# A four-layer graph network: the first batch's query parts on VectorE, and their columns stored in another order

## The chip, the core and the metric

The kernel runs on one core of one Trainium2 chip. The metric is the device time of the core in microseconds (us), for one launch over all 16 batches. Of the kernel before there are three timed runs, and one more execution was taken with the hardware profiler; all rows below are of that one.

## The reference, cut to what matters

Each of 16 batches has 512 nodes with 128 features and a 512 x 512 adjacency matrix of integers. Four layers follow each other, and behind each stands a residual and a layer norm without weights:

```python
x = _layernorm(x + _L0_gnn_ref(x, adj, ...))   # 8-head attention over the neighbours, then an MLP
x = _layernorm(x + _L1_gnn_ref(x, adj, ...))   # 4-head graph attention
x = _layernorm(x + _L2_gnn_ref(x, adj, ...))   # scores (x * a) x^T, softmax, values
x = _layernorm(x + _L3_gnn_ref(x, adj, ...))   # the same with other weights
```

The change is about the start of layer 0, in which queries, keys and values are one and the same matrix:

```python
normed = layer_norm(x, gamma1, beta1)
qkv = normed.reshape(b_, n_, H, HD).transpose(0, 2, 1, 3)      # 8 heads of 16 columns
scores = jnp.einsum('bhqd,bhkd->bhqk', qkv, qkv) * scale
```

and about the last layer norm, which makes the output.

## The kernel before

Each engine runs its own program. `course()` gives one list of places in time, made from tables of numbers (`SCORES`, `WEIGHTS`, `WHEN_SP` and so on) that are shifted by `START[b]`, 14 units for each batch; an engine goes through the list and does the steps that it has at each place. So the order on each engine is fixed, several batches overlap, and semaphores alone decide when a step runs. All DMAs are issued by SyncE (SP), in one queue in its program's order.

Layer 0 of batch b begins as follows. SP loads x into `xin` (`load_x`). VectorE (DVE) takes the mean and the variance of each row (`ln1.stats`, lines 316 to 323). GpSimd (POOL) makes 1/sqrt(variance + eps) (`Norm.roots`, lines 325 to 337), scales the four row tiles into `qn` (`scale_here`, line 348, four instructions of 128x128), applies gamma and beta (`q_affine`, lines 571 and 575; the result goes to `VA`, the values), and splits the fp32 result into three bf16 parts h, m and l in `QP` (`q_part`, lines 564, 566 and 588: round, subtract, round, subtract, round). Only with the three parts do bf16 matmuls give fp32 scores.

SP then turns the parts over with DMA transposes (`turn_parts`, `qT<-QP`, four per batch), writes them to DRAM (`keep_parts`, `query_parts<-qT`), and loads them back twelve times (`stack`, line 449), six blocks of 16 partitions into `stL` and six into `stR`, 128 KB each, 1536 KB in all. One block holds for each of a head's 16 columns (a partition) the 8 heads with 512 nodes each. After `stack` of batch 0, SP issues 26 loads of constants, then the adjacency matrix of batch 1, the mask's transposes of batch 0 (`turn_mask`), the parts of batch 1 (`turn_parts`), and the rows of maxima of batch 0 (`max_rows`, `stR<-mT`, line 466), which the weights of batch 0 need (line 1093).

TensorE (PE) makes scores S from `stL` and `stR` (line 1066), DVE adds the bias and takes maxima (line 856), POOL splits the maxima (`split`), PE and ScalarE (ACT) turn them over, SP lays them into `stR`, and PE makes the scores again with the maxima and the mask added (lines 1093 and 1094), of which ACT takes the exponential (line 721). The order in DRAM is set by two lines:

```python
part = parts_dram[b % 2].rearrange("s (h d) n -> s d h n", d=D0)       # stack, reads
nc.dram_tensor("query_parts", (2, 3, P, N), bf16, kind="Internal")     # s parts, P columns, N nodes
```

The first of them reads 1 KB rows (512 nodes of bf16) that stand 16 KB apart. At the end of a batch, `ln_out` norms the result of the last layer: statistics on DVE, roots and four scalings (line 348, `xo<-OC`) on POOL, then `store` on SP (line 484).

Of the kernel before, what the change touches and what calls it, by code (L numbers as in the profile page):

```python
# [8 lines left out]
ALU = mybir.AluOpType  # L9
# [3 lines left out]
B, N, D = 16, 512, 128  # L13
# [196 lines left out]
def adj_resnorm_kernel(nc, x, adj, gamma1, beta1, gamma2, beta2, W1, b1, W2, b2, Wl1, WTl1, bl1, al1,  # L210
                       a2s, a3s, out):
    ctx = ExitStack()
    with ctx:  # L213
# [89 lines left out]
        class Norm:  # L303


            def __init__(self, name, roots=4):
# [7 lines left out]
                self.done = steps(name + "_done", NT)  # L314
# [30 lines left out]
            def scale_here(self, pool, b, src, dst):  # L345
                pool.wait_ge(self.root.sem, self.root.upto(b, 2))  # L346
                for t in range(NT):
                    pool.tensor_scalar(dst[:, t, :], src[:, t, :], self.mv[:, t, 0:1], self.rs[:, t:t + 1],  # L348
                                       ALU.subtract, ALU.mult).then_inc(self.done.sem, 1)

        ln2, lnf, ln_x2, ln_x3 = (Norm(name) for name in ("ln2", "lnf", "ln_x2", "ln_x3"))
        ln1, ln_out, ln_g = (Norm(name, roots=2) for name in ("ln1", "ln_out", "ln_g"))
# [21 lines left out]
        def heads(m):  # L374
            return m.rearrange("p t (h d) -> p t h d", h=H0)

# [25 lines left out]
        def ring(use, b):  # L402
            return T[T_RANK[use, b] % RING_T]

        @block.sync
        def _(sp):
# [34 lines left out]
            def stack(b):  # L441
# [4 lines left out]
                part = parts_dram[b % 2].rearrange("s (h d) n -> s d h n", d=D0)  # L446
# [35 lines left out]
            def store(b):  # L482
                sp.wait_ge(ln_out.done.sem, ln_out.done.upto(b, NT))
# [67 lines left out]
        def _(pool):  # L551
# [10 lines left out]
            def round_off(v, b, k, part, left, src):  # L562
                pool.wait_ge(v.sem, v.upto(b, k - 1))
                pool.tensor_copy(part, src).then_inc(v.sem, 1)
                pool.wait_ge(v.sem, v.upto(b, k))
                pool.tensor_tensor(left, src, part, ALU.subtract).then_inc(v.sem, 1)

            def q_affine(b):
                pool.wait_ge(s_qload, 16 * 2)
                pool.wait_ge(ln1.done.sem, ln1.done.upto(b, NT))  # L570
                pool.tensor_tensor(qn[:, :, :], qn[:, :, :], rows_of(g1b), ALU.mult).then_inc(q_v.sem, 1)
                pool.wait_ge(q_v.sem, q_v.upto(b, 1))
                if b >= 3:
                    pool.wait_ge(s_value, valued("A", H0 - 1, b - 3))
                pool.tensor_tensor(VA[b % 3][:, :, :, 0:D0], heads(qn[:, :, :]), heads(rows_of(be1b)),
                                   ALU.add).then_inc(q_v.sem, 1)

            def q_part(b, k):
# [707 lines left out]
```

## Time and profile before

| | us |
|---|---|
| median of 3 runs | 1351.73 |
| lowest and highest of them | 1350.11, 1352.77 |
| the profiled execution, its own time | 1350.57 |
| its span in the trace | 1348.8 |

The span reaches from the first to the last instruction of the trace; 1.8 us of the execution lie around it. In the trace PE is busy for 91% of the span, ACT for 78%, DVE for 77% and POOL for 47%. The mean granted clock of TensorE is 0.978 of full speed. A busy PE is not a PE at its peak, since matmuls are pipelined.

### The profile page before, as it was taken

To read this page: it belongs to the slowest core of one execution; us is meant where nothing else is said; L and a number is where in the kernel's file an instruction comes from. 1 tells how busy PE (TensorE), PEld (TensorE's weight loads), DVE (VectorE), ACT (ScalarE), POOL (GpSimd) and SP (SyncE) were. 2 spreads that over 40 slices of the span, in tenths; PEclk is the share of its full clock that TensorE was granted. 3 is DMA by queue.
4 is the path that set the end of the run, shared out by engine and by line. 5 is a ranking of instruction groups with operands and counts; after the bars stand their busy time and mean duration, and the time that the engine had idled before them with its cause. 6 is when DMAs were issued, how large, how long until landed. Compare 5 with 4: busy or idle time off the path is not lost. (4 is left out here: it accounts for less than half of the span.)

```text
span 1348.8 us, 27408 instructions
## 1 busy us (share of the span) xinstructions
PE 1232.8 (91%) x8884; PEld 734.8 (54%) x8974; DVE 1039.0 (77%) x2977; ACT 1049.3 (78%) x2257; POOL 634.9 (47%) x858
## 2 busy tenths in 40 slices
PE   0687999999999999999999999999999999998864
PEld 0123355666565565666565665656665655656543
DVE  5555879888888978888888978898888888575832
ACT  1145698979797988979797989979797979887842
POOL 4235263646554564645564554736465325242221
PEclk9988999999999999999999999999999999989986
DMA  4756252415352332605253523525152511010000
GB/s 100 136 93 133 69 103 56 97 29 107 69 107 69 87 77 65 111 23 99 67 107 69 106 61 81 90 60 109 21 107 68 99 27 41 10 48 2 17 17 9
DMA packets 145745, 95.83 MB, mean 71 GB/s; under 512 B 72128, under 2 KB 129088, under 8 KB 145600
## 3 DMA queue, kind: packets, MB, share of 16 engines
q1 hardware_dynamic: 145600, 94.03, 33.2%
q8 instruction: 74, 1.21, 0.4%
q14 instruction: 71, 0.58, 0.2%
HBM read 63.84 MB, written 14.68 MB: 58 GB/s over the span
## 5 line engine op out<-in xcount | busy, mean ns | idle before, releaser
L856 DVE CUSTOM_DVE_ANT_0 spill<-S,bias 128x512 bf16<-128x512 f32 x512 | 335.2, 685 | 105.1 <-PE S L1066 104.2
L721 ACT ACTIVATE PT<-T 128x512 f32<-128x512 f32 x512 | 281.1, 597 | 107.9 <-PE T L1094 56.0
L866 DVE CUSTOM_DVE_ANT_0 Y<-S,bias 128x512 f32<-128x512 f32 x384 | 254.5, 686 | 86.0 <-PE S L1066 68.8
L701 ACT ACTIVATE Y<-Y 128x512 f32<-128x512 f32 x384 | 275.1, 723 | 12.6 <-DVE Y L874 12.4
L723 ACT ACTIVATE PT<-T 128x512 f32<-128x512 f32 x384 | 207.2, 596 | 49.6 <-PE T L1105 47.7
L1066 PE MATMUL S<-stR,stL 96*128 96x512 bf16 x512 | 189.5, 399 | 52.4 <-DMA stR<-query_parts 50.8
L874 DVE SCALAR_TENSOR_TENSOR Y<-Y 128x2052 f32<-128x2052 f32 x96 | 222.4, 2316 | 2.4
L1105 PE MATMUL T<-identf,Y 128*128 128x128 f32 x1536 | 207.1, 279 | 11.7 <-ACT Y L701 7.4
L1105 PEld LDWEIGHTS T<-identf,Y 128*128 128x128 f32 x1536 | 177.7, 143 | 58.9 <-issue 30.4
L1093 PE MATMUL T<-stR,stL 99*128 99x512 bf16 x512 | 197.1, 385 | 8.7 <-issue 5.0
L1094 PE MATMUL T<-mask,identh 128*128 128x512 bf16 x422 | 162.0, 384 | 0.0
L1120 PE MATMUL OA<-PT,VA 128*32 128x512 f32 x1024 | 144.6, 603 | 0.0
L1142 PEld LDWEIGHTS OR<-x,PT 128*128 128x128 f32 x1024 | 127.2, 193 | 14.2 <-issue 7.2
L1066 PE MATMUL S<-xT,xaT 128*128 128x512 f32 x256 | 129.9, 617 | 3.2 <-ACT xT L741 3.2
L1142 PE MATMUL OR<-x,PT 128*128 128x128 f32 x1024 | 129.2, 278 | 0.7
L1066 PEld LDWEIGHTS S<-stR,stL 96*128 96x128 bf16 x512 | 49.1, 99 | 141.3 <-issue 90.7
L1093 PEld LDWEIGHTS T<-stR,stL 99*128 99x128 bf16 x512 | 50.3, 98 | 84.6 <-ACT PT L721 29.8
L1066 PE MATMUL S<-st1R,st1L 96*128 96x512 bf16 x256 | 87.3, 383 | 8.1 <-DVE Y L866 5.0
L597 POOL CAST MP<-mxA 128x16 bf16<-128x16 f32 x32 | 34.2, 1069 | 111.3 <-DVE mxA L856 111.3
L330 POOL TENSOR_SCALAR ln_out_ve<-ln_out_mv 128x4 f32<-128x4 f32 x16 | 3.7, 232 | 172.2 <-DVE ln_out_mv L323 172.2
L1094 PEld LDWEIGHTS T<-mask,identh 128*128 128x128 bf16 x512 | 50.7, 99 | 52.8 <-issue 7.1
L348 POOL TENSOR_SCALAR xo<-OC,ln_out_mv,ln_out_rs 128x128 f32<-128x128 f32 x64 | 76.2, 1202 | 3.1 <-POOL ln_out_rs L334 3.0
(130 smaller groups left out, 1894.3 us busy)
## 6 DMA issues: line engine op xcount, KB each, us to landing
adji<-in_adj SPq DMA_DIRECT2D x16, 1024.0 KB, 5.8
adjj<-in_adj SPq DMA_DIRECT2D x16, 1024.0 KB, 6.1
stL<-query_parts SPq DMA_DIRECT2D x96, 128.0 KB, 4.7
stR<-query_parts SPq DMA_DIRECT2D x96, 128.0 KB, 6.9
query_parts<-qT SPq DMA_DIRECT2D x16, 384.0 KB, 3.1
xin<-in_x SPq DMA_DIRECT2D x16, 256.0 KB, 3.5
layer_result<-x SPq DMA_DIRECT2D x16, 256.0 KB, 6.1
out<-xo SPq DMA_DIRECT2D x16, 256.0 KB, 6.4
```

Source lines behind the costliest of these rows:

```text
L701: act.activation(y, y, ACT.Exp, bias=Y[n % 2][:, i, N:N + 1], scale=-1.0, accum_out=total).then_inc(s_exp, 1)
L721: act.activation(dst, src, ACT.Exp, scale=D0 ** -0.5).then_inc(s_weighed, 1)
L723: act.activation(dst, src, ACT.Copy).then_inc(s_weighed, 1)
L856: dve.tensor_tensor_reduce(out=spill[:, n % NT, :], in0=src, in1=bias0[b % 2][:, i, :], scale=1.0, scalar=-3e38, op0=ALU.add, op1=ALU.max, ...
L866: dve.tensor_tensor_reduce(out=Y[r % 2][:, i, 0:N], in0=src, in1=bias1[b % 2][:, rows, :], scale=-1.0, scalar=3e38, op0=ALU.add, op1=ALU.m ...
L874: dve.scalar_tensor_tensor(out=Y[p][:, :, :], in0=Y[p][:, :, :], scalar=0.2, in1=Y[p][:, :, :], op0=ALU.mult, op1=ALU.min).then_inc(s_leak, 1)
L1066: pe.matmul(S[n % RING_S][:, :], lhsT, rhs, start=True, stop=True).then_inc(s_score, 1)
L1093: pe.matmul(dst[:, :], stL[b % 2][:, h, P * j:P * (j + 1)], stR[b % 2][:, h, :], start=True, stop=False)
L1094: pe.matmul(dst[:, :], identh[:, :], mask0[b % 2][:, j, :], start=False, stop=True).then_inc(s_weigh, 1)
L1105: ins = pe.transpose(dst[:, P * j:P * (j + 1)], Y[r % 2][:, i, P * j:P * (j + 1)], identf[:, :])
L1120: ins = pe.matmul(OA[W0 * h:W0 * (h + 1), :], VA[b % 3][:, j, GROUP * g + h, :], PT[n % 2][:, h, :], start=(j == 0), stop=(j == NT - 1))
L1142: ins = pe.matmul(OR[:, D * i:D * (i + 1)], PT[n % 2][:, i, P * j:P * (j + 1)], (x2 if kind == "C" else x3)[:, j, :], start=(j == 0), stop ...
```

## The change

It does four things.

1. For batch 0 alone, DVE does `scale_here`, `q_affine` and the three `q_part` steps, directly behind its statistics of that batch. POOL still makes the roots, and does these steps for batches 1 to 15.
2. For batch 15 alone, DVE does the last norm's scaling.
3. `QP` holds a part's 128 columns in the order (d h) in place of (h d): column d of all 8 heads side by side. `qT` and `query_parts` follow, and `stack` reads "s (d h) n -> s d h n", so the 8 rows of one partition are 8 KB in one piece. The rounding steps write and read `QP` with a step of 8 elements (16 bytes).
4. `scale_here` is two instructions over 128x512 (subtract the mean, multiply by the root, both broadcast) in place of four over 128x128. The second waits for the first.

```diff
             def scale_here(self, pool, b, src, dst):
                 pool.wait_ge(self.root.sem, self.root.upto(b, 2))
-                for t in range(NT):
-                    pool.tensor_scalar(dst[:, t, :], src[:, t, :], self.mv[:, t, 0:1], self.rs[:, t:t + 1],
-                                       ALU.subtract, ALU.mult).then_inc(self.done.sem, 1)
+                over_row = [P, NT, D]
+                pool.tensor_tensor(dst[:, :, :], src[:, :, :], self.mv[:, :, 0:1].broadcast_to(over_row),
+                                   ALU.subtract).then_inc(self.done.sem, 1)
+                pool.wait_ge(self.done.sem, self.done.upto(b, 1))
+                pool.tensor_tensor(dst[:, :, :], dst[:, :, :], self.rs[:, :].rearrange("p (t a) -> p t a", a=1).broadcast_to(over_row),
+                                   ALU.mult).then_inc(self.done.sem, 1)
...
+        def by_column(m):
+
+            return m.rearrange("p t (d h) -> p t h d", h=H0)
...
+        def q_part(eng, b, k):
+            part, rest = by_column(QP[:, :, k, :]), heads(qn[:, :, :])
+            if k == 0:
+                if b:
+                    eng.wait_ge(s_qturn, 16 * NT * b)
+                round_off(eng, q_v, b, 3, part, rest, VA[b % 3][:, :, :, 0:D0])
+            if k == 1:
+                round_off(eng, q_v, b, 5, part, rest, rest)
+            if k == 2:
+                eng.wait_ge(q_v.sem, q_v.upto(b, 6))
+                eng.tensor_copy(part, rest).then_inc(q_v.sem, 1)
...
-                part = parts_dram[b % 2].rearrange("s (h d) n -> s d h n", d=D0)
+                part = parts_dram[b % 2].rearrange("s (d h) n -> s d h n", h=H0)
...
                     ln_out.roots(pool, b)
-                    if b:
-                        pool.wait_ge(s_out, 16 * b)
-                    ln_out.scale_here(pool, b, OC, xo)
+                    if b < B - 1:
+                        if b:
+                            pool.wait_ge(s_out, 16 * b)
+                        ln_out.scale_here(pool, b, OC, xo)
...
                     ln_out.stats(dve, b, OC)
+                    if b == B - 1:
+                        dve.wait_ge(s_out, 16 * b)
+                        ln_out.scale_here(dve, b, OC, xo)
...
                     ln1.stats(dve, b, xin[b % 3])
+                    if b == 0:
+                        ln1.scale_here(dve, b, xin[b % 3], qn)
+                        q_affine(dve, b)
+                        for k in range(3):
+                            q_part(dve, b, k)
```

`round_off` and `q_affine` move out of POOL's program unchanged and take the engine as an argument.

In DVE's program the statistics of batch 0 (BN_STATS, BN_AGGR) are at the start followed by the bias of batch 0 and by the presets of constants (MEMSET):

```order
1 L320 BN_STATS ln_st<-xin 128x6 x4
2 L323 BN_AGGR ln_mv<-ln_st 128x2 x4
3 L882 TENSOR_SCALAR bias<-adji 128x2048
4 L823 MEMSET minus 128x1
5 L824 MEMSET ones 128x1
6 L826 MEMSET stL 3x4096 x2
```

After the change nine instructions stand between the statistics and the bias:

```order
1 L320 BN_STATS ln_st<-xin 128x6 x4
2 L323 BN_AGGR ln_mv<-ln_st 128x2 x4
3 L348 TENSOR_TENSOR qn<-xin,ln_mv 128x512
4 L351 TENSOR_TENSOR qn<-qn,ln_rs 128x512
5 L422 TENSOR_TENSOR qn<-qn,g1b 128x512
6 L426 TENSOR_TENSOR VA<-qn,be1b 128x32x16
7 L415 CAST QP<-VA 128x4x8x16
8 L417 TENSOR_TENSOR qn<-VA,QP 128x512
9 L415 CAST QP<-qn 128x4x8x16
10 L417 TENSOR_TENSOR qn<-qn,QP 128x512
11 L439 CAST QP<-qn 128x4x8x16
12 L891 TENSOR_SCALAR bias<-adji 128x2048
```

Six two-operand passes and three casts moved ahead of the bias and the presets; on POOL the same steps of batch 0 (one row x4 and seven more) are gone.

On SP's queue the order of issues stays; the place of `stack` for batch 0 was:

```order
6 L439 DMA query_parts<-qT 128x3x512
7 L424 DMA xin<-in_x 128x4x128
8 L449 DMA stL<-query_parts 16x8x512 x6
9 L449 DMA stR<-query_parts 16x8x512 x6
10 L408 DMA b2b<-in_L_gnn_b 128x128
```

and is now:

```order
6 L475 DMA query_parts<-qT 128x3x512
7 L460 DMA xin<-in_x 128x4x128
8 L485 DMA stL<-query_parts 16x4096 x6
9 L485 DMA stR<-query_parts 16x4096 x6
10 L444 DMA b2b<-in_L_gnn_b 128x128
```

The same twelve loads are issued, each of 16 rows of 4096 elements in place of 16 times 8 rows of 512.

## Rows read from the trace of the kernel before

**Rows 1.** By stretch: length, busy PE, PEld, DVE, ACT, POOL; TensorE clock, DMA share, GB/s.
```profile
0.00:75.00 75.00, 25.19 (x76) 6.88 (x77) 40.39 (x105) 10.19 (x14) 26.67 (x46) 1.00 0.64 120
75.00:150.00 75.00, 64.22 (x313) 26.01 (x319) 42.72 (x140) 41.98 (x76) 34.79 (x53) 0.91 0.44 95
600.00:675.00 75.00, 74.66 (x557) 45.40 (x562) 63.95 (x186) 65.48 (x142) 40.41 (x53) 1.00 0.36 79
```

**Rows 2.** Timeline of PE: start, us, instruction, [idle before it and what ended it].
```profile
40.81 12.99 PE L1066 MATMUL S<-stR,stL 96*128 96x512 bf16 x22 [40.81 <-DMA stR<-query_parts]
...
77.40 1.44 PE L1066 MATMUL S<-stR,stL 96*128 96x512 bf16 x3 [4.92 <-DMA stR<-query_parts]
...
126.09 0.88 PE L1066 MATMUL S<-stR,stL 96*128 96x512 bf16 x3 [4.52 <-DMA stR<-query_parts]
...
554.19 0.38 PE L1066 MATMUL S<-stR,stL 96*128 96x512 bf16 x1 [0.37 <-DMA stR<-query_parts]
...
628.92 0.38 PE L1066 MATMUL S<-stR,stL 96*128 96x512 bf16 x1
```

**Rows 3.** Timeline of POOL: batch 0's norm and parts, and batch 1's last part.
```profile
5.26 1.05 POOL L334 TENSOR_TENSOR ln_rs<-ln_ve,mhalf 128x4 f32<-128x4 f32 x1
6.41 3.13 POOL L348 TENSOR_SCALAR qn<-xin,ln_mv,ln_rs 128x128 f32<-128x128 f32 x4
9.68 1.26 POOL L571 TENSOR_TENSOR qn<-qn,g1b 128x512 f32<-128x512 f32 x1
...
17.02 0.61 POOL L588 CAST QP<-qn 128x512 bf16<-128x512 f32 x1
...
41.44 0.61 POOL L588 CAST QP<-qn 128x512 bf16<-128x512 f32 x1
```

**Rows 4.** Timeline of SP's queue over the first two batches.
```profile
17.66 5.19 SPq L432 DMA_TRANSPOSE qT<-QP  x4
...
26.88 2.70 SPq L449 DMA_DIRECT2D stL<-query_parts  x6
...
53.88 5.11 SPq L432 DMA_TRANSPOSE qT<-QP  x4
59.03 1.89 SPq L466 DMA_DIRECT2D stR<-mT  x3
...
64.02 2.71 SPq L449 DMA_DIRECT2D stL<-query_parts  x6
```

**Rows 5.** Single microseconds as in rows 1: load of x, then stacks (33 to 625).
```profile
2.00:3.00 1.00, 0.00 (x0) 0.00 (x0) 0.00 (x0) 0.00 (x0) 0.00 (x0) 1.00 0.82 236
...
33.00:34.00 1.00, 0.00 (x0) 0.00 (x0) 0.00 (x0) 0.00 (x0) 1.00 (x3) 1.00 1.17 132
...
621.00:622.00 1.00, 1.00 (x6) 0.16 (x8) 1.00 (x8) 0.85 (x3) 0.62 (x4) 1.00 1.17 165
625.00:626.00 1.00, 1.00 (x12) 1.00 (x11) 1.00 (x1) 1.00 (x3) 1.00 (x1) 1.00 0.94 130
```

**Rows 6.** Timelines of DVE and ACT: bias, batch 1's statistics, batch 0's first maxima.
```profile
10.30 1.72 DVE L882 TENSOR_SCALAR bias<-adji 128x2048 bf16<-128x2048 int32 x1 [5.55 <-DMA adji<-in_adj]
...
29.65 0.35 DVE L323 BATCH_NORM_AGGREGATE ln_mv<-ln_st 128x2 f32<-128x6 f32 x4
...
55.25 0.27 ACT L741 ACTIVATE mT<-T 48x128 bf16<-48x128 bf16 x1 [41.08 <-PE T L1157]
```

**Rows 7.** Groups of DVE instructions: shapes, count, busy us, mean ns, idle before.
```profile
L920 DVE TENSOR_TENSOR sumx<-T,sumx 128x512 f32<-128x512 f32 x16 | 11.1, 691 | 29.8 <-PE T L1165 29.8
...
L842 DVE TENSOR_SCALAR w1s<-w1s,g2c 128x512 f32<-128x512 f32 x1 | 0.5, 466 | 0.0
```

**Rows 8.** Timeline of the end.
```profile
1340.82 1.04 POOL L334 TENSOR_TENSOR ln_out_rs<-ln_out_ve,mhalf 128x4 f32<-128x4 f32 x1
1342.04 3.13 POOL L348 TENSOR_SCALAR xo<-OC,ln_out_mv,ln_out_rs 128x128 f32<-128x128 f32 x4 [0.18 <-POOL ln_out_rs L334]
1345.20 0.37 SPq L484 DMA_DIRECT2D out<-xo  x1
```

More of the change, by code:

```diff
@@ L303, in adj_resnorm_kernel, with __init__ @@
         class Norm:
-            def __init__(self, name, roots=4):
+            def __init__(self, name, roots=4, passes=NT):
                 self.st, self.mv = sb(name + "_st", [P, NT, 6]), sb(name + "_mv", [P, NT, 2])
@@ L313, in __init__ @@
                 self.root = steps(name + "_root", roots)
-                self.done = steps(name + "_done", NT)
+                self.passes, self.done = passes, steps(name + "_done", passes)
             def stats(self, dve, b, src):
@@ L403, in ring, with round_off, q_affine @@
             return T[T_RANK[use, b] % RING_T]
+        def round_off(eng, v, b, k, part, left, src):
+            eng.wait_ge(v.sem, v.upto(b, k - 1))
+            eng.tensor_copy(part, src).then_inc(v.sem, 1)
+            eng.wait_ge(v.sem, v.upto(b, k))
+            eng.tensor_tensor(left, src, part, ALU.subtract).then_inc(v.sem, 1)
+        def q_affine(eng, b):
+            eng.wait_ge(s_qload, 16 * 2)
+            eng.wait_ge(ln1.done.sem, ln1.done.upto(b, 2))
+            eng.tensor_tensor(qn[:, :, :], qn[:, :, :], rows_of(g1b), ALU.mult).then_inc(q_v.sem, 1)
+            eng.wait_ge(q_v.sem, q_v.upto(b, 1))
+            if b >= 3:
+                eng.wait_ge(s_value, valued("A", H0 - 1, b - 3))
+            eng.tensor_tensor(VA[b % 3][:, :, :, 0:D0], heads(qn[:, :, :]), heads(rows_of(be1b)),
+                               ALU.add).then_inc(q_v.sem, 1)
+        def q_part(eng, b, k):
[9 more added lines that the diff above has]
+                eng.tensor_copy(part, rest).then_inc(q_v.sem, 1)
         @block.sync
@@ L482, in store @@
             def store(b):
-                sp.wait_ge(ln_out.done.sem, ln_out.done.upto(b, NT))
+                sp.wait_ge(ln_out.done.sem, ln_out.done.upto(b, 2))
                 sp.dma_start(tiles(out, b), xo[:, :, :]).then_inc(s_out, 16)
@@ L560, in _ @@
             pool.wait_ge(s_const, 6)
[L562 to L578, printed above, removed]
-                part = QP[:, :, k, :]
-                if k == 0:
-                    if b:
-                        pool.wait_ge(s_qturn, 16 * NT * b)
-                    round_off(q_v, b, 3, heads(part), heads(qn[:, :, :]), VA[b % 3][:, :, :, 0:D0])
-                if k == 1:
-                    round_off(q_v, b, 5, part, qn[:, :, :], qn[:, :, :])
-                if k == 2:
-                    pool.wait_ge(q_v.sem, q_v.upto(b, 6))
-                    pool.tensor_copy(part, qn[:, :, :]).then_inc(q_v.sem, 1)
             def split(b, g):
@@ L668, in _ @@
                         pool.wait_ge(q_v.sem, q_v.upto(b, 0))
[L669 to L671 removed]
+                        ln1.scale_here(pool, b, xin[b % 3], qn)
+                if b := on(at, WHEN_POOL["q_affine"]):
+                    q_affine(pool, b)
                 for k in range(3):
[L673 to L674 removed]
+                    if b := on(at, WHEN_POOL[f"q_part{k}"]):
+                        q_part(pool, b, k)
             def general_pool(b):
@@ L928, in attend @@
                     norm = ln_x3 if OC_TURN[before - 1][0] == "C" else ln_out
-                    dve.wait_ge(norm.done.sem, norm.done.upto(OC_TURN[before - 1][1], NT))
+                    dve.wait_ge(norm.done.sem, norm.done.upto(OC_TURN[before - 1][1], norm.passes))
                 dve.wait_ge(oc_r[k].sem, oc_r[k].upto(b, 1))
```

11 lines of the change are left out of this document (3 added, 8 removed).

## The prediction, made before the changed kernel ran

> **What bounds the kernel now.** I read the busy time by stretch first. In a steady stretch of 75 us PE is busy for 74.66 us [rows 1]: matmuls set the pace there, one batch per 75 us, and no edit removes a matmul. What can move is time in which PE waits: 49.8 us of the first 75 us and 10.8 us of the next [rows 1]. The timeline of PE says for whom. It starts at 40.81, when the twelve loads of the first stack have landed, waits 4.92 us for the second stack and 4.52 us for the third; in the steady part the same wait is at most a few tenths, as at 554.19 [rows 2]. So the change is worth what it takes off the first 130 us, plus what it takes off the end.
>
> The second view is SP's queue. Batch 0's parts are done on POOL at 17.02 + 0.61 = 17.63, and the transposes are issued at 17.66 [rows 3, 4]: nothing but POOL holds them. From there SP is the chain. The stack goes out from 26.88, and the maxima rows of batch 0, on which its weights wait, at 59.03, right behind the transposes of batch 1, which end at 53.88 + 5.11 = 58.99 [rows 4]. ACT had those maxima ready at 55.52 [rows 6], 3.5 us before SP came to them. So whatever makes the first parts earlier makes SP earlier and with it all that follows; a first stack that lands earlier by itself does not, since it would only lengthen the 3.5 us.
>
> **Part 1: batch 0 on DVE.** On POOL the work takes from the root's end, 6.31, to 17.63 [rows 3]. On DVE it is six two-operand passes and three casts over 128x512. The trace has no such pass with both operands in SBUF; the nearest is 691 ns with one in PSUM, and the nearest one-operand pass is 466 ns [rows 7]. I take 0.69 for a pass, 0.60 for a cast that writes every eighth element (between the two), and 0.05 for each handover: 6 x 0.74 + 3 x 0.65 = 6.4 us, so the parts are done at 6.4 + 6.4 = 12.8, which is 4.8 us earlier. Bounds: with 0.55 and 0.35 it takes 4.8 us (6.4 us earlier); if the step of 16 bytes doubles the three casts and the two subtractions that touch `QP`, about 9.2 us (2.0 us earlier).
>
> The cost is that DVE's bias and presets come later. The bias started at 10.30 and starts now near 12.8, 2.5 us later; batch 1's statistics, the last thing before the first maxima, ended at 30.0 [rows 6] and end near 32.5. The first scores then come at 40.81 - 4.8 = 36.0, so 3.5 us of cover are left. POOL starts batch 1's parts from those statistics: they ended at 42.05 and end near 44.5, while SP turns to them at 53.88 - 4.8 = 49.1 [rows 3, 4]. Some 4.5 us are left for strided casts on POOL. **Gain 4.8 us.**
>
> **Part 2: the last norm.** Root done at 1341.86; four scalings from 1342.04 end at 1345.17; the store follows at 1345.20 [rows 8]. Two passes of 0.74 on DVE from 1341.9 end at 1343.4. **Gain 1.8 us** (1.5 to 2.1 with the bounds above).
>
> **Part 3: rows of 8 KB.** It would be worth most if the length of a row set the rate of the stack. The first stack, 1536 KB, takes 13.9 us from first issue to landing [rows 2, 4], at 132 GB/s with the DMA engines full (share 1.17); a later one runs at 165 GB/s with the same rows and the same share [rows 5]. The load of x has rows of 512 bytes, half of the stack's, and moves 236 GB/s at a share of 0.82 [rows 5]. Thus a short row is not what is slow. What differs is that x goes to 128 partitions and each load of the stack to 16, and the change leaves that as it is. So I cost part 3 at nothing: the bytes go to the same partitions in the same order. Its unknown has two sides, which are rivals B and C.
>
> The Trainium skill, page "SBUF — State Buffer", section "Door 1: The DMA port swizzle (why `[64,N]` ≈ `[32,N]`)", says that the bandwidth of a transfer depends on how many of 16 ports its partitions reach, and gives 104 GB/s measured for partitions 0 to 15. By that figure alone a stack would take an estimated 15.1 us before and after; the rows show 132 and 165 GB/s, more than the page, so twelve such loads must overlap somewhat, and the measurement decides. By that rule the sum stays as it is below; were the length of a row the limit, it would be that of rival B.
>
> **Part 4: two passes on POOL.** Two passes at 1.26 (as line 571) in place of 3.13 us for four instructions save some 0.6 us twice a batch [rows 3]. POOL is busy for 40.4 of 75 us in the steady part [rows 1] and nothing on PE waits for it there. The strided casts and subtractions may cost more than that saves; either way it lies beside PE's work. **Zero.**
>
> **Sum.** 1350.57 - 4.8 - 1.8 = 1344.0 against the profiled execution's own time. The median of the runs is 1.2 us above that execution, which would give 1345.1; I say 1344.5.
>
> **Rivals.**
>
> *B, the stack does get faster.* If 8 KB rows let it run at 236 GB/s, 1.57 MB take 6.7 us, with 1.5 us until the first bytes move 8.2 in place of 13.9. The stacks of batches 1 and 2 then land 5 us or more earlier, and PE's waits of 4.92 and 4.52 us go [rows 2]. From 75 to 150 us the mean granted clock is 0.91 [rows 1], which is 13 us at the lower level (1.2 GHz), behind such a wait; without it up to 3 us come back. Together 16 to 20 us: 1331 to 1335. For it speaks that eight times fewer descriptors are queued; against it the load of x. The Trainium skill, page "DMA: Bandwidth & Descriptors", section "Why small descriptors are slow (HBM only)", names a fixed overhead of about 3 cycles per packet. For 1 KB that would be an estimated 9% of a transfer, 1 us of the two waits each; no row here shows it.
>
> *C, the stack gets slower* (the other side). With one 8 KB piece per engine and load, the twelve loads may overlap less. In a good steady batch the stack lands near 626.3 and the first score is made at 628.92 [rows 2, 5], 2.6 us of cover; in a bad one there is none (0.37 us of wait at 554.19). At 110 GB/s in place of 155 it would take 14.3 in place of 10.1 us, PE would wait about 1.6 to 4 us in each of 12 batches, and the end is 20 us later or more: about 1365. It decides from about 120 GB/s on, where 0.5 us per batch eats the gain. No stack in the trace is below 130 GB/s while it runs.
>
> *D, the head start is lost.* The strided writes cost DVE the upper bound and POOL's parts come late once or twice in the first batches: 2.0 + 1.8 less 1 to 3 us leaves 1347 to 1350. The 4.5 us of cover on POOL speak against it.
>
> **How the numbers follow.** Forecast A (1341 to 1348 with the bounds of parts 1 and 2 and the 1.2 us between the executions) 0.52, B 0.25, D 0.13, C 0.10. A measurement of this kernel can tell about 0.2%, 2.7 us. A and B are faster, D is mostly within 0.2%, C slower; with a little of A's and D's edges: faster 0.77, same 0.12, slower 0.11. The range takes in A, B and D, and leaves out C and the far end of B: 1329 to 1351. A alone would be 1341 to 1348.
>
> **What would show it.** Right: transposes of batch 0 issued near 12.8, PE's first score near 36, maxima rows near 54.2, waits of 4 to 5 us for the second and third stack still there, stacks at 130 to 165 GB/s, steady PE at 74.66 of 75, the last store near 1345.2 - 6.6. Wrong: stack seconds above 200 GB/s or below 120, a wait for `query_parts` in every steady batch, DVE's nine instructions longer than 9 us, or the maxima rows not moving with the parts.

## The result, and the profile after

The changed kernel is slower: a median of 1363.94 us (1362.87 to 1367.66, 4 runs), against 1350.92 us of the kernel before on the same chip. The ratio is 1.0103, with a 95% interval of 1.0081 to 1.0125: some 13 to 14 us more, where 6.6 us less had been predicted. The profiled execution is the longest of the four, 1367.66 us, with a span of 1365.9.

The first view is the busy time by stretch (length, busy PE, PEld, DVE, ACT, POOL, granted clock, DMA share, GB/s), as in [rows 1].

```profile
0.00:75.00 75.00, 25.77 (x76) 7.05 (x77) 48.52 (x114) 10.30 (x14) 22.21 (x34) 1.00 0.65 121
75.00:150.00 75.00, 66.09 (x318) 26.41 (x323) 44.55 (x144) 43.46 (x78) 45.26 (x48) 0.91 0.39 97
600.00:675.00 75.00, 74.16 (x552) 44.90 (x557) 63.99 (x185) 64.47 (x141) 44.39 (x50) 1.00 0.36 79
```

The two first stretches are a little fuller than in [rows 1], by 0.58 and 1.87 us of PE: the head start exists. The steady stretch has lost 0.50 us of PE, and POOL has gained 4.0 us. Over one whole batch (321.58 to 397.34, from one stack's first issue to the next) PE is busy for 74.92 us and idle for 0.84, where the kernel before has 74.45 and 0.35 (389.47 to 464.27). So the loss lies where the prediction expected nothing, and only half of it stands as idle time of PE; the other half stands as busy time, and no row here says why. The timeline of PE says for whom it waits; the numbers in brackets are the idle time before the row and what ended it, as in [rows 2].

```profile
39.02 12.98 PE L1083 MATMUL S<-stR,stL 96*128 96x512 bf16 x22 [39.02 <-DMA stR<-query_parts]
...
76.24 1.44 PE L1083 MATMUL S<-stR,stL 96*128 96x512 bf16 x3 [4.81 <-DMA stR<-query_parts]
...
207.36 0.66 PE L1168 MATMUL T<-identf,x 128*128 128x128 f32 x4 [2.99 <-ACT x L342]
...
432.86 0.66 PE L1168 MATMUL T<-identf,x 128*128 128x128 f32 x4 [0.47 <-ACT x L342]
```

The wait for the first stack is 1.8 us shorter than in [rows 2], the one for the second stack is as long. New in the steady part is a wait for ACT's `x`, the scaled input of layer 2, first of 2.99 us and then of about 0.5 us in every batch that has four more behind it; in the kernel before these batches wait once, 0.20 us at 202.86. `x` needs the root of layer 2's norm, which POOL computes. This is POOL's timeline at that place in a steady batch, first of the changed kernel and then of a kernel with the old order of `QP`'s columns (heads_together below), in which it is as in the kernel before.

```profile
347.14 1.28 POOL L620 TENSOR_TENSOR cB<-cB,x 128x512 f32<-128x512 f32 x1 [6.36 <-DVE cB L924]
348.36 2.53 POOL L415 CAST QP<-VA 128x512 bf16<-128x512 f32 x1
350.97 1.57 POOL L417 TENSOR_TENSOR qn<-VA,QP 128x512 f32<-128x512 f32 x1
352.63 1.10 POOL L330 TENSOR_SCALAR ln_x_ve<-ln_x_mv 128x4 f32<-128x4 f32 x1
...
355.11 0.20 POOL L337 TENSOR_TENSOR ln_x_shift<-ln_x_minus,ln_x_rs 128x4 f32<-128x4 f32 x1
355.25 2.49 POOL L415 CAST QP<-qn 128x512 bf16<-128x512 f32 x1
```

```profile
333.84 1.28 POOL L620 TENSOR_TENSOR cB<-cB,x 128x512 f32<-128x512 f32 x1 [6.36 <-DVE cB L924]
335.05 0.62 POOL L415 CAST QP<-VA 128x512 bf16<-128x512 f32 x1
335.75 1.15 POOL L417 TENSOR_TENSOR qn<-VA,QP 128x512 f32<-128x512 f32 x1
337.35 0.23 POOL L330 TENSOR_SCALAR ln_x_ve<-ln_x_mv 128x4 f32<-128x4 f32 x1 [0.45 <-DVE ln_x_mv L323]
...
338.97 0.20 POOL L337 TENSOR_TENSOR ln_x_shift<-ln_x_minus,ln_x_rs 128x4 f32<-128x4 f32 x1
```

`q_part0` of a batch, the cast `QP<-VA` and the subtraction behind it, stands in POOL's queue between `combine_b` (`cB`) and the norm's roots (`ln_x_...`) of the batch four before it. The cast, which now writes every eighth element, takes 2.53 us in place of 0.62, the subtraction 1.57 in place of 1.15. From the start of `cB` to the end of the shift it was 5.33 us and is 8.17. The difference, 2.84 us, is 1.9 of the cast, 0.4 of the subtraction, less the 0.4 us by which POOL used to wait for VectorE there, and 0.9 of the first small instruction of the norm. That one takes 1.10 and not 0.23 us, because it now begins while VectorE's second bias runs. The next rows, from another steady batch, show the same meeting: VectorE's bias and POOL's instruction end 0.09 us apart (580.84 and 580.93).

```profile
579.51 1.33 DVE L898 TENSOR_SCALAR bias<-adjj 128x2048 bf16<-128x2048 int32 x1
```

```profile
579.83 1.10 POOL L330 TENSOR_SCALAR ln_x_ve<-ln_x_mv 128x4 f32<-128x4 f32 x1
```

The Trainium skill, page "SBUF — State Buffer", section "🔬 SBUF: two separate sides", states that GpSimd shares one pair of ports with VectorE as an exclusive lock, taken by some of VectorE's instructions and not by all, and that the instruction that starts second waits until the first is done. These rows agree with it (0.09 us between the two ends); that the bias takes this lock is inferred from the times, and no run isolates it.

What the delay costs is seen on ACT, whose timeline shows the scaling of `x` in the two kernels, first the changed one.

```profile
352.39 1.58 ACT L732 ACTIVATE PT<-T 128x512 f32<-128x512 f32 x3
355.43 1.65 ACT L342 ACTIVATE x<-cB,ln_x_shift,ln_x_rs 128x128 f32<-128x128 f32 x4 [1.46 <-POOL ln_x_shift L337]
```

```profile
339.09 1.58 ACT L732 ACTIVATE PT<-T 128x512 f32<-128x512 f32 x3
340.53 1.64 ACT L342 ACTIVATE x<-cB,ln_x_shift,ln_x_rs 128x128 f32<-128x128 f32 x4
```

With the old order ACT comes to `x` at 340.53, and the shift has been ready since 339.17: 1.36 us of slack. Of a delay of 2.84 us 1.46 us are left, in which ACT waits with all that stands behind `x` in its queue. In the first batch after the start the same wait is larger for PE (2.99 us at 207.36).

The start of each stack's loads on SP shows how this adds up. Against the kernel before, the changed kernel is ahead by 2.2 us at batch 0 (24.71 in place of 26.88) and by 1.0 at batch 3; from batch 3 to batch 4 it falls 6.9 us back, and from then on the period is 75.74 us (batches 5 to 11) where it was 74.93 (74.8 in most batches). At batch 15 it is 16.8 us behind.

Of the 6.9 us some 4 belong to this one execution: its granted clock falls twice at places where the other kernel that has the same wait (first_apart below: 2.98 us at 207.15) keeps 1.00. Busy times and clock of the changed kernel there:

```profile
184.00:186.00 2.00, 1.27 (x10) 0.87 (x9) 1.72 (x9) 2.00 (x6) 1.39 (x3) 1.00 0.01 4
186.00:188.00 2.00, 1.04 (x7) 0.51 (x5) 0.70 (x2) 2.00 (x8) 1.84 (x4) 0.92 0.00 0
188.00:190.00 2.00, 1.67 (x9) 1.43 (x8) 0.00 (x0) 1.76 (x5) 0.92 (x1) 0.50 0.00 0
...
208.00:210.00 2.00, 2.00 (x8) 1.06 (x6) 1.41 (x5) 2.00 (x5) 1.92 (x3) 0.54 0.00 0
```

PE is busy for 2.31 of 4 us, and then the clock is at the lower level (1.2 GHz) until about 194; it is there again from about 208 to 211.6, behind the wait for `x`. In first_apart PE is busy for 2.32 of 4 us at the first of these places and the clock stays at 1.00; its fall from batch 3 to 4 is 2.8 us. The changed kernel's other three executions are 2.9 to 4.8 us shorter than the profiled one. A clock that falls there needs no long cast ahead of the norm: behind_l_parts below has a granted clock of 0.77 from 180 to 195 us and falls 2.7 us back (71.6 us from batch 3 to 4, 68.9 in the kernel before).

### The profile page after: what moved, and what is told of

Same layout as the page of the kernel before. It is cut to its first block and busy times, and to the rows that moved or that the text cites. A ratio compares the mean times of both kernels' runs of the same rounds, so it can differ in the third digit from the quotient of the medians.

```text
span 1365.9 us, 27344 instructions
## 1 busy us (share of the span) xinstructions
PE 1243.9 (91%) x8884; PEld 737.9 (54%) x8974; DVE 1056.5 (77%) x2988; ACT 1049.6 (77%) x2257; POOL 689.6 (50%) x783
## 5 line engine op out<-in xcount | busy, mean ns | idle before, releaser
L883 DVE SCALAR_TENSOR_TENSOR Y<-Y 128x2052 f32<-128x2052 f32 x96 | 229.0, 2386 | 2.4
L605 POOL CAST MP<-mxA 128x16 bf16<-128x16 f32 x32 | 59.6, 1862 | 92.9 <-DVE mxA L865 92.9
L330 POOL TENSOR_SCALAR ln_x_ve<-ln_x_mv 128x4 f32<-128x4 f32 x32 | 19.5, 609 | 156.2 <-DVE ln_x_mv L323 155.2
L620 POOL TENSOR_TENSOR cB<-cB,x 128x512 f32<-128x512 f32 x16 | 20.4, 1275 | 121.3 <-DVE cB L924 121.3
```

What stands on the lines that cost most here:

```text
L883: dve.scalar_tensor_tensor(out=Y[p][:, :, :], in0=Y[p][:, :, :], scalar=0.2, in1=Y[p][:, :, :], op0=ALU.mult, op1=ALU.min).then_inc(s_leak, 1)
```

## The experiments

Four theories stood at the outset. **Theory 1:** POOL's casts with a step of 16 bytes are four times as long and stand ahead of layer 2's norm in POOL's queue. **Rival 2:** the rows of 8 KB make the stack's transfers slower. **Rival 3:** the norm in two passes on POOL costs. **Rival 4:** batch 0's work on VectorE pushes something late. A fifth, on the end of the span, came up later. The period given below is the mean distance of the stack's first issues from batch 5 to batch 11, out of each run's profile; the first score is PE's first matmul of scores. The ratios are to the kernel before, run on the same chip, with their 95% intervals. The rows come from several chips, on which the median of the kernel before lay between 1348.86 and 1351.49 us, so two rows are best compared by their ratios.

| run | median us | ratio | first score | period |
|---|---|---|---|---|
| kernel before | 1351.73 | | 40.81 | 74.93 |
| changed kernel | 1363.94 | 1.0103 [1.0081, 1.0125] | 39.02 | 75.74 |
| heads_together | 1344.09 | 0.9952 [0.9936, 0.9969] | 34.84 | 74.82 |
| layout_alone | 1371.34 | 1.0150 [1.0133, 1.0167] | 47.22 | 75.73 |
| behind_roots | 1396.46 | 1.0327 [1.0303, 1.0351] | 38.82 | 78.50 |
| two_passes_alone | 1348.88 | 0.9983 [0.9971, 0.9995] | 39.78 | 74.86 |
| first_apart | 1365.49 | 1.0131 [1.0114, 1.0147] | 43.84 | 75.85 |
| others_apart | 1352.86 | 1.0040 [1.0026, 1.0054] | 43.56 | 74.80 |
| behind_l_parts | 1350.44 | 1.0009 [0.9998, 1.0019] | 38.23 | 74.82 |
| rows_by_keep | 1346.96 | 0.9983 [0.9973, 0.9993] | 37.15 | 74.80 |
| three_more | 1357.70 | 1.0062 [1.0047, 1.0077] | 41.60 | 75.33 |
| one_more | 1350.28 | 1.0001 [0.9989, 1.0014] | 41.59 | 74.93 |
| vector_alone | 1344.36 | 0.9960 [0.9946, 0.9974] | 35.04 | 74.82 |
| flag_first | 1344.17 | 0.9941 [0.9927, 0.9954] | 35.18 | 74.85 |
| last_on_pool | 1345.52 | 0.9952 [0.9939, 0.9966] | 36.30 | 74.83 |

### heads_together

```diff
-            part, rest = by_column(QP[:, :, k, :]), heads(qn[:, :, :])
+            part, rest = heads(QP[:, :, k, :]), heads(qn[:, :, :])
...
-                part = parts_dram[b % 2].rearrange("s (d h) n -> s d h n", h=H0)
+                part = parts_dram[b % 2].rearrange("s (h d) n -> s d h n", d=D0)
```

> The changed kernel with the old order of QP's columns (a head's 16 together), so with the old rows of 1 KB in the stack's loads: parts 1, 2 and 4 of the change without part 3. Theory 1 (POOL's casts, four times longer because they write with a step of 16 bytes, stand ahead of layer 2's norm in POOL's queue): casts back at about 0.61 us, period back at 74.8 us, the head start the predicted 4 to 5 us and the tail's 1.8 us kept, about 1344 us. Rival 2 (the rows of 8 KB slow the transfers): the same here. Rival 3 (the norm in two passes on POOL is what costs): the period stays near 75.7 us, about 1360 us. Rival 4 (batch 0's work on VectorE pushes something late): the loss of about 7 us near 200 us stays, about 1353 us.

Measured: 0.9952, period 74.82, as theory 1 had it; rival 3 is out, since the two passes are still there, and rival 4, since batch 0 is still VectorE's. The rows on POOL and ACT stand in the section above. Theory 1 and rival 2 are not told apart by this run, since it takes back the casts and the rows together.

### layout_alone

This is part 3 on the kernel before: `by_column` in `q_part`, the new order in `stack`, and nothing else.

> The kernel before with part 3 alone: QP's columns by column and then head, written by POOL in all batches, and the stack's loads with rows of 8 KB. Theory 1: the changed kernel's 17 us of loss between its first score and its last root, and some 6 us more at the start, where POOL's three casts and two subtractions of batch 0 get longer and lie on the path: 1368 to 1375 us, period 75.7. Rival 2: slower too, by the transfers: the stack's loads would take longer from issue to landing than 4.7 (stL) and 6.9 us (stR). Rivals 3 and 4: 1351 us.

Measured: 1.0150, period 75.73: part 3 alone makes the whole loss of the period, and 6.3 us at the start besides (the first stack goes out at 33.14 in place of 26.88), for there POOL's longer casts are on the path. The median time of a load from issue to landing is 4.4 us for `stL` and 6.6 for `stR`, against 4.7 and 6.9: not longer, which speaks against rival 2.

### rows_by_keep

The casts write contiguously, and the keep step brings the rows in DRAM into the new order:

```diff
-            part, rest = by_column(QP[:, :, k, :]), heads(qn[:, :, :])
+            part, rest = heads(QP[:, :, k, :]), heads(qn[:, :, :])
...
-                sp.dma_start(parts_dram[b % 2].rearrange("s p n -> p s n"), qT[:, :, :]).then_inc(s_part, 16)
+                rows = parts_dram[b % 2].rearrange("s (d h) n -> h d s n", h=H0)
+                for h in range(H0):
+                    sp.dma_start(rows[h], qT[D0 * h:D0 * (h + 1), :, :]).then_inc(s_part, 16)
```

> The changed kernel with QP's columns in the old order, so that all casts write contiguously, but with the rows in DRAM in the new order, made so by the keep step: eight transfers of 16 partitions each in place of one of 128. The stack's loads read rows of 8 KB as in the changed kernel. Theory 1: as with the old order throughout, 1344 us, give or take 2 us for the eight transfers. Rival 2 (rows of 8 KB cost): above 1350 us. If rows of 8 KB were faster (as the change's words suggest): the first stack takes clearly less than the 13.5 to 14.3 us between its first issue and the first score in all runs so far, and the time is below 1342 us.

Measured: 0.9983, period 74.80. Rival 2 is out: with all rows of 8 KB and contiguous casts the period is the old one. The median is 2.9 us above that of heads_together, just beyond what was expected; by the ratios, 0.9983 against 0.9952, it is some 4 us. The first score tells where 2.3 us of that are: it comes later, since the eight transfers of the keep step take 3.62 us to issue where one takes 0.39, and the first stack goes out at 23.53 in place of 21.34. The stack itself is no faster: 13.6 us from first issue to first score, against 13.5 in heads_together with rows of 1 KB, 13.9 in the kernel before [rows 2, 4] and 14.3 in the changed one. Single microseconds in the middle of the first stack, first with rows of 8 KB (rows_by_keep, then the changed kernel), then of 1 KB (heads_together):

```profile
30.00:31.00 1.00, 0.00 (x0) 0.00 (x0) 1.00 (x8) 0.00 (x0) 0.00 (x0) 1.00 1.04 139
```

```profile
31.00:32.00 1.00, 0.00 (x0) 0.00 (x0) 0.62 (x2) 0.00 (x0) 0.00 (x0) 1.00 0.87 107
```

```profile
29.00:30.00 1.00, 0.00 (x0) 0.00 (x0) 1.00 (x1) 0.00 (x0) 0.00 (x0) 1.00 1.17 139
```

The rate of a single microsecond scatters more with rows of 8 KB: 131 to 156 GB/s here (29 to 35 us) and 107 to 131 in the changed kernel (28 to 37), against 132 to 141 in heads_together and 130 to 132 in the kernel before, both with rows of 1 KB. The lowest and the highest of these rates both belong to long rows, and over the whole stack the length of a row makes no difference that these runs can tell.

### first_apart and others_apart

The two halves of the layout on the kernel before: a part is written apart and read in long rows if it is in the set, `(0,)` in the one run and `(1, 2)` in the other.

```diff
-                part = QP[:, :, k, :]
+                part, rest = (by_column if k in (0,) else heads)(QP[:, :, k, :]), heads(qn[:, :, :])
```

> The kernel before with the high part alone (q_part0) written with the heads' columns apart, and read by the stack in rows of 8 KB; the middle and low parts stay as they were. POOL's cast QP<-VA stands ahead of layer 2's norm in POOL's queue. Theory 1: that one cast makes the norm late, so the period goes to about 75.7 us and the time to 1362 to 1368 us (of it 2 us at the start, where batch 0's first cast is on the path). Theory 1 in the form that any added POOL work costs alike: a third of the loss, 1356 to 1358 us. Rival 2 (rows of 8 KB): a third of the stack's loads changed, so also some 1356 to 1358 us.

> The counterpart: the middle and low parts (q_part1, q_part2) written apart, the high part as before. These casts stand behind layer 2's norm in POOL's queue; the first of them stands ahead of l_parts. Theory 1: the norm is not late, ACT's scaling x is on time and the period stays at 74.8 us; about 4.5 us more at the start (two casts and a subtraction of batch 0): 1353 to 1357 us. Any added POOL work costs alike, or rival 2 with two thirds of the loads changed: 1363 us or more, period above 75.2.

Measured: one long cast ahead of the norm gives the whole loss, 1.0131 with period 75.85 (one of its batches took 76.3); two long casts behind the norm, more POOL work, give 1.0040 and a period of 74.80. Where the 0.4% is lost is not shown: the first stack goes out 4.0 us later, but in the profiled execution, the fastest of the five, the stack of batch 3 is only 0.2 us late and that of batch 15 only 0.4. So for the period it is not the amount of POOL work that counts but which instruction stands behind it. In others_apart the long cast comes right behind the shift and takes even 3.49 us, as it now meets VectorE's bias (571.04 to 572.30), and the period does not grow by it:

```profile
571.03 0.20 POOL L337 TENSOR_TENSOR ln_x_shift<-ln_x_minus,ln_x_rs 128x4 f32<-128x4 f32 x1
571.17 3.49 POOL L568 CAST QP<-qn 128x512 bf16<-128x512 f32 x1
```

### behind_roots

```diff
-    "q_part0": -6.3125, "q_part1": -4.736328125,
+    "q_part0": -5.0, "q_part1": -4.736328125,
```

> The changed kernel with one number of POOL's table changed, so that a batch's first cast and subtraction (q_part0) stand behind the second layer's norm (x2_roots) and not ahead of it; the casts are as long as in the changed kernel. Theory 1, in the form that the place in the queue is what costs: ACT's scaling x no longer waits 2 to 4 us for POOL, the period goes back to about 74.8 us, 1347 to 1352 us. Theory 1 in the form that POOL is simply too busy: about 1360 us. Rivals 2 to 4: 1364 us, no change.

Measured: 1.0327, much slower, which no theory had expected. Layer 2's norm is on time, and PE no longer waits for `x` in the steady part (four waits in all, those of the last batches, which the kernel before has too), but it waits about 1.9 us in each batch for `st1R`, the scores' operand of layer 2 that `l_parts` and six small loads on SP make. POOL's timeline:

```profile
586.25 1.28 POOL L620 TENSOR_TENSOR cB<-cB,x 128x512 f32<-128x512 f32 x1 [6.36 <-DVE cB L924]
589.76 0.24 POOL L330 TENSOR_SCALAR ln_x_ve<-ln_x_mv 128x4 f32<-128x4 f32 x1 [2.23 <-DVE ln_x_mv L323]
...
591.52 3.49 POOL L415 CAST QP<-VA 128x512 bf16<-128x512 f32 x1
...
596.69 2.50 POOL L415 CAST QP<-qn 128x512 bf16<-128x512 f32 x1
...
600.74 0.60 POOL L639 CAST lph<-lsd 8x512 bf16<-8x512 f32 x1
...
604.54 2.56 POOL L644 CAST lpl<-lsd 8x512 bf16<-8x512 f32 x1
```

```profile
612.16 0.82 PE L1083 MATMUL S<-st1R,st1L 96*128 96x512 bf16 x2 [1.88 <-DMA st1R<-lpl]
```

In the changed kernel the first long cast ran while POOL would have waited for VectorE's statistics. Moved behind the norm, it leaves a hole of 2.23 us and then stands, with the second one, in a row ahead of `l_parts`, whose last cast ends 20.9 us behind the start of `cB` (607.10 - 586.25); in the changed kernel that is 16.5 us. Of the 4.3 us more, 2.2 are the hole and 2.0 are `lpl`, which takes 2.56 and not 0.60 us, beginning while an instruction of VectorE (`Y`, 603.67 to 606.63) runs. The rest of the longer period goes with a granted clock of 0.98 in the steady stretch from 600 to 675 us, where it was 1.00 [rows 1]. So the place in the queue does decide, but the number chosen only moved the delay from one waiter to the next.

### behind_l_parts

```diff
-    "q_part0": -6.3125, "q_part1": -4.736328125,
+    "q_part0": -4.703125, "q_part1": -4.6015625,
```

> The changed kernel with two numbers of POOL's table changed: a batch's first and second cast and subtraction (q_part0, q_part1) stand behind both layer 2's norm and the parts of layer 2's scores (l_parts), so that nothing that PE soon waits for stands behind a long cast. POOL's work is as much as in the changed kernel. Theory 1, by the place in the queue: period 74.8 us, first score near 39 us as in the changed kernel, no waits for st1R in the steady part; 1345 to 1351 us. If POOL's load as such, or the 8 KB rows, cost: 1360 us or more.

Measured: 1.0009, period 74.82, no wait for `st1R` in the steady part: the long casts, as many and as long, cost nothing per batch when both waiters stand ahead of them. By the ratios, 1.0009 against 1.0103, it is some 12.7 us faster than the changed kernel. Against heads_together it lacks 3.4 us at the first score and 2.6 us between the stacks of batch 3 and 4 (71.6 us apart, 68.9 in heads_together), with the fall of its clock told above.

### three_more and one_more

```diff
                     round_off(q_v, b, 3, heads(part), heads(qn[:, :, :]), VA[b % 3][:, :, :, 0:D0])
+                    for i in range(3 if b else 0):
+                        if i or b > 1:
+                            pool.wait_ge(more.sem, more.upto(b - 1, i))
+                        pool.tensor_copy(heads(spare[:, :, :]), VA[b % 3][:, :, :, 0:D0]).then_inc(more.sem, 1)
```

> The kernel before, with three more casts of the kind of L415 (contiguous, 0.61 us each and 0.07 between) into a spare tile, behind q_part0 and so ahead of layer 2's norm in POOL's queue, from batch 1 on; nothing is written with a step and the DMA rows are the old ones. They take some 2.0 us of POOL, about as much as q_part0 got longer (1.9 for the cast, 0.4 for the subtraction). Theory 1, that the delay alone does it: period near 75.6 us, the loss of several us near 200 us as well, 1358 to 1366 us. If it needs the writes with a step (a disturbance of the other engines' accesses, say) or the rows: 1349 to 1352 us.

> The same with one more cast, 0.68 us. Layer 2's norm waited 0.45 us for VectorE in the kernel before, so 0.2 us of it comes through. Theory 1 with little slack behind that wait: period up by 0 to 0.25 us, 1350 to 1354 us. A loss as large as with three would mean that a threshold decides, and not the length.

Measured: three contiguous casts give 1.0062 and a period of 75.33, one gives 1.0001 and 74.93 (74.82 from batch 7 to 13). POOL's timeline of three_more in a steady batch:

```profile
343.71 1.27 POOL L618 TENSOR_TENSOR cB<-cB,x 128x512 f32<-128x512 f32 x1 [6.30 <-DVE cB L921]
...
346.71 1.97 POOL L589 CAST spare<-VA 128x512 bf16<-128x512 f32 x3
...
351.24 0.20 POOL L339 TENSOR_TENSOR ln_x_shift<-ln_x_minus,ln_x_rs 128x4 f32<-128x4 f32 x1
```

The delay alone does it, without any step or long row; the loss with three is a little below what was expected. From the start of `cB` to the end of the shift it is 5.33 us before, 6.42 with one more, 7.73 with three more and 8.17 in the changed kernel: delays of 1.09, 2.40 and 2.84 us cost about 0, 0.53 and 0.94 us per batch. (Each loss is against 74.80, the period of an undisturbed batch.) That fits a slack of about 1.9 us and a loss of the rest in full. 1.36 us of the slack are ACT's, seen above: ACT waits 1.03 us for the shift in three_more and 1.46 in the changed kernel, each about the delay less 1.36. No row here shows the other half microsecond. With one more cast the delay was expected to be 0.2 us and is 1.09, for an instruction of the norm meets VectorE's bias there too: the shift takes 1.09 and not 0.20 us. So nearly 0.9 us of every one of these delays is that meeting and not a cast.

### write_steps

```diff
+        SHAPES = [(t, k) for t in (spare[:, :], hpre[:, 0, :]) for k in (1, 2, 4, 8, 16)]
...
+                eng.tensor_copy(t.rearrange("p (d h) -> p h d", h=k),
+                                qn[:, :, :].rearrange("p t d -> p (t d)").rearrange("p (h d) -> p h d", h=k)).then_inc(s_step, 1)
```

> The disputed cost by itself. The kernel before with ten casts of 128 x 512 from fp32 appended to POOL's program, and ten to VectorE's behind those: to bf16 and to fp32, each with 1, 2, 4, 8 and 16 elements between neighbours of the write (the whole result fills 512 places in each). Its total time means nothing; the casts' own times are read. Theory 1: POOL's bf16 cast takes 0.6 us at a step of 1 and 2.5 us at 8; where between them it jumps is open. VectorE's takes 0.6 and 1.3 us. If the long cast came from contention with other engines and not from the step, all ten take about the same here, where nothing else runs.

POOL's casts to bf16 with 1, 2, 4, 8 and 16 elements between neighbours, one after the other, and VectorE's with 1 and 8:

```profile
1347.27 0.61 POOL L414 CAST spare<-qn 128x512 bf16<-128x512 f32 x1
1347.94 0.75 POOL L414 CAST spare<-qn 128x512 bf16<-128x512 f32 x1
1348.76 1.32 POOL L414 CAST spare<-qn 128x512 bf16<-128x512 f32 x1
1350.14 2.45 POOL L414 CAST spare<-qn 128x512 bf16<-128x512 f32 x1
1352.65 2.32 POOL L414 CAST spare<-qn 128x512 bf16<-128x512 f32 x1
```

```profile
1359.78 0.43 DVE L414 CAST spare<-qn 128x512 bf16<-128x512 f32 x1 [17.21 <-POOL hpre L414]
...
1361.50 1.30 DVE L414 CAST spare<-qn 128x512 bf16<-128x512 f32 x1
```

The length of the cast is the step's: 0.61 us at a step of 2 bytes, 1.32 at 8 and 2.45 at 16 with no other engine busy, and no more at 32. VectorE goes from 0.43 to 1.30. The same copies to fp32 cost POOL at most 1.10 us.

### two_passes_alone and vector_alone

The first is part 4 on the kernel before, the second parts 1 and 2 with norms in four passes and the old order of columns.

> The kernel before with part 4 alone: POOL's norms ln1 and ln_out in two passes over all four tiles and not four over one each. Theory 1: within 2 us of 1351. Rival 3: slower by most of the loss, 1360 us or more.

> The kernel before with parts 1 and 2 alone: batch 0's norm, affine step and parts and the last batch's last norm on VectorE, norms in four passes of one tile each, contiguous parts. The prediction's terms: 4.8 and 1.8 us, so 1342 to 1346 us; if the two passes of part 4 give what they gave by themselves (0.2%), 2 us more than the run with parts 1, 2 and 4: about 1346 us.

Measured: 0.9983 and 0.9960. Rivals 3 and 4 are out a second time. Part 4 is worth something only where a norm is on the path: batch 0's transposes go out 0.9 us sooner (16.75 in place of 17.66), the last store 2.33 in place of 3.34 us behind its root. On VectorE it makes no difference that these runs can tell: 0.9960 with four passes, 0.9952 with two.

### flag_first and last_on_pool

In the changed kernel the store goes out 1.6 us behind the last root, against 3.3 [rows 8], and yet the span ends 6.9 us behind the root in both (1365.9 - 1359.04 and 1348.8 - 1341.86). The timeline of the changed kernel's end shows what comes last now:

```profile
1358.00 1.04 POOL L334 TENSOR_TENSOR ln_out_rs<-ln_out_ve,mhalf 128x4 f32<-128x4 f32 x1
1359.14 0.69 DVE L348 TENSOR_TENSOR xo<-OC,ln_out_mv 128x512 f32<-128x512 f32 x1 [1.55 <-POOL ln_out_rs L334]
1359.87 0.69 DVE L351 TENSOR_TENSOR xo<-xo,ln_out_rs 128x512 f32<-128x512 f32 x1
1360.48 0.16 DVE L996 TENSOR_REDUCE fmax<-flags 128x1 f32<-128x16 f32 x1
1360.59 0.37 SPq L520 DMA_DIRECT2D out<-xo  x1
1360.70 0.19 PE L1243 MATMUL T<-ones,fmax 128*1 128x1 f32 x2 [5.79 <-DVE fmax L996]
1360.92 0.15 DVE L999 TENSOR_SCALAR flag<-T 1x1 int32<-1x1 f32 x1 [0.28 <-PE T L1243]
```

The flag, which decides whether a general program runs behind the main one and which every engine reads, is made on VectorE behind the norm and comes 4.8 us ahead of the end; in the kernel before it was ready at 1340.89, 4.3 us ahead of the store. Theory 5: the flag ends the span. flag_first moves the norm behind the flag; last_on_pool gives the last norm back to POOL, in two passes.

```diff
             dve.tensor_scalar(flag[:, :], X[0:1, 0:1], 0.0, None, ALU.is_gt).then_inc(s_flag, 1)
+            dve.wait_ge(s_out, 16 * (B - 1))
+            ln_out.scale_here(dve, B - 1, OC, xo)
```

> The kernel of heads_together with the last batch's last norm on VectorE behind the flag's three instructions (fmax, PE's matmul of it, flag) and not ahead of them. In heads_together, as in the changed kernel, the root is done 6.8 us ahead of the span's end, against 6.9 in the kernel before, though the store goes out 1.8 us sooner behind it; the flag is ready last, some 4.8 us ahead of the end. Theory 5 (the flag, which all engines read, ends the span once the norm stands ahead of it): the flag is ready before the norm begins, the span ends 3.6 us behind the store as in the kernel before, root to end about 5.2 us, 1.6 us less than heads_together: 1342 to 1343 us. Rival (the end takes as long behind a norm on VectorE for another reason, in the store itself): no change, 1344 us, root to end 6.8 us.

> The kernel of heads_together with the last batch's last norm on POOL again, in two passes: parts 1 and 4 without part 2. Theory 5: part 2 gives nothing in the changed kernel's form; root to end 6.3 us as in the run with part 4 alone, so the time is that of heads_together or 0.5 us less: 1343.5 to 1344.5 us. If part 2 is worth what the prediction said of it, less the 0.9 us that two passes on POOL save by themselves: 1345 us, root to end 7.7 us.

Measured: 1344.17 and 1345.52, ratios 0.9941 and 0.9952, not to be told from heads_together by time. From the root's end to the span's end it is 6.8 us in heads_together, 5.8 in flag_first (1343.5 - 1337.66) and 5.9 in last_on_pool (1344.6 - 1338.70). So the flag's place costs about 0.9 us (root to end is 6.4 to 6.9 us in the six runs with the flag last), less than the 1.6 expected: the span now ends 4.3 us behind the store, not 3.6. The 5.9 us of last_on_pool lie below both figures expected of it, 6.3 and 7.7. VectorE's last instruction ends 4.3 us ahead of the end in flag_first, and 4.4 to 5.1 us in those six runs, so it looks as if what VectorE does behind its last instruction (the flag's reading and the branch, which the trace doesn't list) ends the span; no run isolates that. The norm on VectorE at the end is worth nothing against two passes on POOL.

## Why the prediction was wrong

**The step that failed** is in part 4: "The strided casts and subtractions may cost more than that saves; either way it lies beside PE's work. **Zero.**" What was read for it, POOL busy for 40.4 of 75 us [rows 1], is a share, and says nothing on what stands behind each instruction in POOL's queue. In POOL's table `x2_roots` comes right behind `q_part0`, and ACT and PE wait for it. The longer cast and what came of it made the norm 2.84 us late, past a slack of about 1.9, and that is 0.94 us in each batch with four more to come, about 11 us, and some 3 us once near 200 us (first_apart shows both without parts 1, 2 and 4, and with the clock at 1.00 there). With the 4.2 us by which the first score comes later than in heads_together, these are some 18 of the 20 us between the two kernels by their ratios; the rest is not traced. The price of a strided cast on POOL was never put down: the cast was costed only on VectorE, at 0.60 us, or twice that if "the step of 16 bytes doubles the three casts"; on POOL it is a factor of 4. The margin given for POOL, "Some 4.5 us are left", was that of batch 1's parts on SP, and it held by 0.44 us: they ended at 51.80, SP came at 52.24.

**Part 1** had its mechanism right and was too dear by the same step. Predicted were transposes at 12.8; they went out at 15.47, a gain of 2.2 us and not 4.8. These are VectorE's rows for batch 0:

```profile
9.28 1.30 DVE L415 CAST QP<-VA 128x512 bf16<-128x512 f32 x1
10.61 1.07 DVE L417 TENSOR_TENSOR qn<-VA,QP 128x512 f32<-128x512 f32 x1
```

A pass without `QP` is 0.69, as taken. The cast is 1.30 where 0.60 was taken, and the subtraction that reads `QP` 1.07: the lower bound of the prediction, "about 9.2 us (2.0 us earlier)", is almost what came, 9.15 us from the root at 6.29 to 15.44. Some of that is luck: with the prediction's own terms doubled the sum is 9.6 us and not 9.2, and of the terms the casts came out longer than double and the subtractions shorter. With contiguous writes (heads_together) a cast takes 0.43, the transposes go out at 12.11 and the first score is made at 34.84, 6.0 us sooner than in [rows 2]; so the term was then even larger than 4.8. Its cost, VectorE's bias later and the maxima rows behind it, was covered as reckoned: the maxima rows went out at 57.39, 1.6 us sooner than in [rows 4], where the transposes had gained 2.2.

**Part 2** was right up to the store (1.8 us sooner behind the root) and wrong in that the store set the end: from root to end the span gained 0.1 us. With the flag moved ahead of the norm 0.9 us of it come back; what holds the rest is not shown. The prediction had moved two passes on VectorE without asking what stands behind them in its queue, the same omission as in part 4.

**Part 3** was right in its price for the stack: 13.5 and 13.9 us from first issue to first score with rows of 1 KB, 13.6 and 14.3 with rows of 8 KB. Single microseconds of the changed kernel did fall "below 120", a sign named for a wrong prediction, and yet PE's wait for the second stack was as long as before. What part 3 left out is what the new order costs the engine that writes it. Rivals B (faster) and C (slower) both fall, and with C the only case that the prediction had on the slower side: the time came out near its 1365 us, but no stack was late. Rival D named the strided writes and VectorE's share of them, and looked for POOL's only in the first batches.

**The sum.** 1344.5 us was forecast for a change without dear writes, and heads_together, which is that change without part 3, measured 1344.09. The agreement is in part chance: part 1 gave some 6 us and not 4.8 (part 4's shorter norm is no part of that, since vector_alone has its first score at 35.04 without it), part 2 next to nothing and not 1.8. "DVE's nine instructions longer than 9 us" was among the signs given for a wrong prediction, and it came true.

## What to carry to other kernels

When an instruction on a lightly loaded engine gets longer, read what stands behind it in that engine's queue and who waits for that, and compare the delay with the slack of that waiter in the trace; the engine's busy share doesn't answer it. A layout chosen for a DMA is paid by the engine that writes it: measure that write first, and if it must be long, put it behind every instruction that a busier engine waits for, as behind_l_parts did. And when work moves to an engine at the end of a program, look at what that engine has to do behind it.

## What was not expected of the hardware

- On POOL a cast of 128x512 from fp32 to bf16 takes 0.61, 0.75, 1.32, 2.45 and 2.32 us with 2, 4, 8, 16 and 32 bytes between neighbours of the write, on VectorE 0.43, 0.45, 0.73, 1.30 and 1.24. Reading the bf16 operand with a step of 16 bytes lengthens a subtraction from 1.15 to 1.57 us on POOL and from 0.69 to 1.07 on VectorE. The Trainium skill, page "GPSIMD Engine Reference", section "7. Performance pitfalls for Q7 kernels", puts SBUF reads with more than 8 bytes of step, for kernels on GpSimd's cores, at 50% more per element; the subtraction's 37% here is of that kind, with only one of its operands so read.
- A small POOL instruction that meets VectorE's bias over 128x2048 takes 1.10 and not 0.23 us, and a long cast 3.49 and not 2.5.
- Twelve loads of 128 KB from DRAM into 16 partitions each take 13.6 and 14.3 us with rows of 8 KB, 13.5 and 13.9 with rows of 1 KB, from first issue to first score.
